# Setup of an attention block in another order: values times Wo first, x's third chunk sooner, the first tile's sums at once

## The edit

No work is added or left out; calls change places on all four engines, and some waits and one PSUM bank are changed to fit.

- On TensorE the first product of Wo and values stands between the two halves of the key turns, the second ahead of the first product of Wq and keys; x's third chunk is turned ahead of `queries(3)` instead of after it; `queries(4)` and the fourth chunk change places.
- On ScalarE `wo_out` and `first_z(1)` move ahead; `xn_high(2)` and `squares(3)` stand between the two `a_high`; `squares(7)` stands ahead of `xn_high(4)`.
- On VectorE `null_values` moves ahead; `xn_whole(2)` comes ahead of `a_low(0)`; `sum_exps(0)` comes ahead of `values_low(6)` and `xn_whole(4)`.
- On GpSimd `normalise(0)` comes ahead of `xn_low(4)`.
- `turn_values(8)` and `turn_values(9)` move from ahead of tile 1's scores to between them (bank 0 instead of 5 for the first), and `turn_x(5)` from ahead of tile 0's turned probabilities to after `queries(8, (0,))`.

```diff
--- before.py
+++ after.py
@@ -353,7 +353,7 @@
         AJ = [(g, k) for g in range(len(VG)) for k in range(DK)]
         JB = [((7, 5), (6, 4))[n % 2] for n in range(len(AJ))]
         VWJ = [(b, m) for m in range(0, KT, 2) for b in range(B)]
-        VW_BANK = (2, 3, 2, 3, 2, 3, 5, 7, 5, 7)
+        VW_BANK = (2, 3, 2, 3, 2, 3, 5, 7, 0, 7)
         QP = [(0, 1), (2, 3), (2, 3)] + [(0, 1)] * (TILES - 3)
         KTB = ((6, 4), (0, 1))
         KBK = ((5, 6), (2, 3))
@@ -611,7 +611,6 @@
             pool.iota(part_i[:, :], pattern=[[0, 1]], base=0, channel_multiplier=1).then_inc(g_iota, 1)
             xn_low(2)
             xn_low(3)
-            xn_low(4)
 
             def gated_parameters():
                 pool.wait_ge(tanh_done, 1)
@@ -632,6 +631,8 @@
                 if t in TURN:
                     xn_low(TURN[t])
                 normalise(t)
+                if t == 0:
+                    xn_low(4)
                 add_attention(t - 2)
             for t in range(TILES, TILES + 2):
                 add_attention(t - 2)
@@ -889,22 +890,22 @@
             squares(0)
             squares(1)
             key_blocks(0)
+            wo_out(0)
             key_blocks(1)
+            later_norm(1)
             squares(2)
-            later_norm(1)
+            first_z(1)
+            wo_out(1)
             a_high(0)
+            xn_high(2)
+            squares(3)
             a_high(1)
-            first_z(1)
-            squares(3)
-            xn_high(2)
-            wo_out(0)
-            wo_out(1)
+            query_norms(0)
             xn_high(3)
-            query_norms(0)
             squares(4)
             wo_out(2)
+            values_out(0)
             wo_out(3)
-            values_out(0)
             values_out(1)
             a_high(2)
             a_high(3)
@@ -924,11 +925,11 @@
             exps(0)
             values_out(6)
             values_out(7)
+            squares(7)
             xn_high(4)
-            norm_x(5)
-            squares(7)
             values_out(8)
             values_out(9)
+            norm_x(5)
 
             for t in range(1, TILES):
                 n = {9: 0, 10: 4, 13: 8, 14: 12}.get(t)
@@ -1294,24 +1295,24 @@
             wq_low(0)
             xn_low(0)
             wq_low(1)
+            null_values()
             key_sums(0)
             key_sums(1)
             xn_whole(1)
             scale_keys()
             sum_squares(0)
-            null_values()
             sum_squares(1)
             later_stats(1)
             later_norm(1)
+            later_roots(1)
             sum_squares(2)
-            later_roots(1)
+            xn_whole(2)
             a_low(0)
-            a_low(1)
-            xn_whole(2)
             sum_squares(3)
             sums_max(0)
+            a_low(1)
+            xn_whole(3)
             later_stats(2)
-            xn_whole(3)
             query_norms(0)
             sum_squares(4)
             later_stats(3)
@@ -1328,14 +1329,14 @@
             later_roots(2)
             values_low(4)
             values_low(5)
-            sum_squares(6)
             scale_scores(0, 0)
             scale_scores(0, 1)
             scale_scores(0, 2)
+            sum_squares(6)
+            sum_exps(0)
             values_low(6)
             values_low(7)
             xn_whole(4)
-            sum_exps(0)
             sum_squares(7)
             values_low(8)
             values_low(9)
@@ -1512,6 +1513,8 @@
                         pe.wait_ge(kb_put, 2 * B)
                     else:
                         pe.wait_ge(squared, i)
+                if 0 in halves and i == TPB:
+                    pe.wait_ge(vw_lo, 9)
                 if 1 in halves and i in (8, 10, 12):
                     pe.wait_ge(xn_full, DK * (6 + (i - 8) // 2))
                 for n in halves:
@@ -1584,10 +1587,9 @@
                 if n == 0:
                     pe.wait_ge(wqT_in, 16)
                     pe.wait_ge(kb_put, 2 * B)
-                    pe.wait_ge(xn_full, DK * 2)
-                elif n in (2, 3):
+                if n < 4:
                     pe.wait_ge(wv_put, 2 * n + 2)
-                elif n >= 4:
+                else:
                     pe.wait_ge(a_lo, 2 * n - 2)
                 for i in range(i0, i0 + pairs):
                     for s in range(2):
@@ -1605,10 +1607,11 @@
                     pe.wait_ge(vb_ready, len(VG))
                     pe.wait_ge(nullv_put, 1)
                     pe.wait_ge(wo_in, 16)
-                if n < 2:
-                    pe.wait_ge(a_lo, 2 * n + 2)
+                    pe.wait_ge(xn_full, DK * 2)
+                elif n == 1:
+                    pe.wait_ge(kb_put, 2)
                 elif n < 4:
-                    pe.wait_ge(wv_put, 2 * n - 2)
+                    pe.wait_ge(a_lo, 2 * n - 2)
                 else:
                     pe.wait_ge(a_lo, 2 * n + 2)
                 for i in range(i0, i0 + pairs):
@@ -1628,8 +1631,10 @@
                 if n < 2:
                     pe.wait_ge(zeroed, 1)
                     pe.wait_ge(xn_full, DK * (n + 3))
-                elif n < 6 or n >= 8:
-                    pe.wait_ge(vw_lo, n - 1)
+                elif n == 8:
+                    pe.wait_ge(squared, TPB)
+                elif n < 6 or n == 9:
+                    pe.wait_ge(vw_lo, min(n - 1, 8))
                 for r in range(2):
                     for k in range(DK):
                         at = D * r + P * k
@@ -1679,7 +1684,7 @@
                 if g == 0:
                     pe.wait_ge(normed, s + 1)
                     if s == 0:
-                        pe.wait_ge(vw_lo, 9)
+                        pe.wait_ge(vw_lo, 7)
                         pe.wait_ge(zeroed, 2)
                         pe.wait_ge(xn_full, DK * 5)
                     for f, after in enumerate((8, 12)):
@@ -1776,19 +1781,19 @@
             queries(0)
             queries(1)
             key_turns(0)
+            wo_times_values(0)
             key_turns(1)
             queries(2)
+            wo_times_values(1)
             wq_times_keys(0)
+            turn_x(2)
+            queries(3)
             wq_times_keys(1)
-            queries(3)
-            wo_times_values(0)
-            turn_x(2)
-            wo_times_values(1)
+            queries(4)
             turn_x(3)
-            queries(4)
             wo_times_values(2)
+            turn_values(0)
             wo_times_values(3)
-            turn_values(0)
             turn_values(1)
             wq_times_keys(2)
             wq_times_keys(3)
@@ -1808,13 +1813,13 @@
             turn_values(7)
             turn_x(4)
             queries(7)
-            turn_values(8)
-            turn_values(9)
 
             for t in range(1, TILES):
                 for g in range(3):
                     scores(t, g)
-                if t in TURN:
+                    if t == 1 and g:
+                        turn_values(7 + g)
+                if t in TURN and t > 1:
                     turn_x(TURN[t])
                 turn_probs(t - 1, 0)
                 turn_probs(t - 1, 1)
@@ -1826,6 +1831,8 @@
                     hidden_tile(n)
                 elif y is not None:
                     project(y)
+                if t == 1:
+                    turn_x(TURN[t])
                 attend(t - 1, 0)
                 turn_probs(t - 1, 2)
                 if n is not None:
```

## The computation

```python
def _L0_xattn_ref(x, context, Wq, Wkv, Wo, null_kv, q_scale, k_scale, ...):
    xn = layer_norm(x, ln_in_g, ln_in_b)
    cn = layer_norm(context, ln_ctx_g, ln_ctx_b)
    q = xn @ Wq
    k, v = jnp.split(cn @ Wkv, 2, axis=-1)
    ...
    k = jnp.concatenate([k, nk], axis=2)
    v = jnp.concatenate([v, nv], axis=2)
    q = l2_normalize(q) * q_scale
    k = l2_normalize(k) * k_scale
    attn = softmax(einsum('bhid,bhkd->bhik', q, k) * SCALE)
    out = einsum('bhik,bhkd->bhid', attn, v)
    out = out.transpose(0, 2, 1, 3).reshape(B, N, INNER) @ Wo
    return layer_norm(out, ln_out_g, ln_out_b)

x = x + tanh(g_xattn[0]) * xattn(_layernorm(x), ctx, ...)
x = x + tanh(g_ffn[0]) * ffn(_layernorm(x), ...)
```

## Where the time went without the edit

| | us |
|---|---|
| median of 3 runs (lowest, highest) | 324.95 (324.6, 326.59) |
| the profiled execution, its own time | 324.64 |
| its span on the core | 322.8 |
| PE busy | 312.6 (97%) |
| DVE busy | 224.2 (69%) |
| ACT busy | 164.7 (51%) |
| POOL busy | 112.2 (35%) |
| chain that ended last | PE 83%, DVE 8%, ACT 5% |

### Profiler output for the unedited kernel

How to read it: one execution, slowest core, us unless ns; L and a number is a source line. 1 busy time by engine, 2 the same in 40 slices (tenths; PEclk the granted TensorE clock), 3 DMA queues, 4 the chain that set the end, 5 groups by cost and what they waited for, 6 DMA issues and landing times.

```text
span 322.8 us, 5118 instructions
## 1 busy us (share of the span) xinstructions
PE 312.6 (97%) x1917; PEld 275.2 (85%) x1917; DVE 224.2 (69%) x517; ACT 164.7 (51%) x346; POOL 112.2 (35%) x117
## 2 busy tenths in 40 slices
PE   6999799989999999999999999999999999999995
PEld 6397588877998899889989799998989998889895
DVE  3499888577788768887797766668675764643690
ACT  3676875955454644655476424335454326541411
POOL 2002110053254346565508715052250522920121
PEclk9999999999999999999999999999999999999999
DMA  7990000052000000000000000000000039000011
GB/s 269 379 316 19 1 2 0 2 168 92 2 0 3 0 0 2 1 3 0 0 3 0 0 2 0 2 0 2 0 2 0 2 78 247 2 2 0 2 65 69
DMA packets 10003, 14.02 MB, mean 43 GB/s; under 512 B 1243, under 2 KB 8825, under 8 KB 9849
## 3 DMA queue, kind: packets, MB, share of 16 engines
q1 hardware_dynamic: 9905, 13.66, 13.1%
q0 software_dynamic: 64, 0.01, 0.0%
q10 hardware_dynamic: 8, 0.00, 0.0%
HBM read 11.58 MB, written 2.10 MB: 42 GB/s over the span
## 4 chain that ended last, share of the span: by engine, by line
PE 83%; DVE 8%; ACT 5%; DMA 1%; issue 1%; ACTq 0%; POOL 0%; POOLq 0%
PE ps L1477 18%; PE ps L1479 17%; PE ps L1478 17%; PE ps L1669 11%; PE ps L1671 6%; PE ps L1692 5%; PE ps L1549 2%; PE ps L1595 2%; DMA rows<-in_L_xattn_ln_ctx_b_dram 1%; DVE xf L1123 1%; PE ps L1707 1%; DVE kn L1237 1%; PE ps L1863 1%; ACT ck L1005 1%; PE ps L1617 1%
## 5 line engine op out<-in xcount | busy, mean ns | idle before, releaser
L576 POOL TENSOR_TENSOR E<-E,small 128x1248 f32<-128x1248 f32 x16 | 36.4, 2275 | 85.1 <-DVE small L1165 85.1
L1669 PE MATMUL ps<-VW,ph 128*128 128x512 f32 x160 | 58.8, 403 | 0.3 <-DVE pl L1207 0.3
L834 ACT ACTIVATE ph<-ps 128x512 fp32r<-128x512 f32 (+1 forms) x48 | 23.5, 526 | 59.3 <-PE ps L1692 59.3
L1671 PE MATMUL ps<-VW,pl 128*128 128x256 f32 x160 | 44.9, 281 | 0.0
L1207 DVE TENSOR_TENSOR pl<-ps,ph 128x512 fp32r<-128x512 f32 (+1 forms) x48 | 27.3, 597 | 19.6 <-ACT ph L834 19.5
L1669 PEld LDWEIGHTS ps<-VW,ph 128*128 128x128 f32 x160 | 30.0, 188 | 7.5 <-issue 0.9
L570 POOL TENSOR_TENSOR xnl<-xf,xnh 128x512 fp32r<-128x512 f32 x7 | 9.9, 1408 | 71.9 <-ACT xnh L770 71.9
L1477 PE MATMUL ps<-A_all,xnh 128*128 128x390 f32 (+1 forms) x96 | 34.1, 355 | 0.0
L1478 PE MATMUL ps<-A_all,xnh 128*128 128x390 f32 (+1 forms) x96 | 33.8, 352 | 0.0
L1479 PE MATMUL ps<-A_all,xnl 128*128 128x390 f32 (+1 forms) x96 | 33.8, 352 | 0.0
L1156 DVE TENSOR_TENSOR E<-ps,small 128x390 f32<-128x390 f32 (+1 forms) x48 | 27.1, 586 | 7.9 <-PE ps L1479 7.3
(11 more groups left out here) (209 smaller groups left out, 767.6 us busy)
## 6 DMA issues: line engine op xcount, KB each, us to landing
Wkv_s<-in_L_xattn_Wkv_dram SPq DMA_DIRECT2D x2, 1024.0 KB, 6.6
resid<-in_x_dram SPq DMA_DIRECT2D x4, 512.0 KB, 7.6
w_c<-in_L_ffn_Wc_dram SPq DMA_DIRECT2D x2, 768.0 KB, 7.8
out_dram<-yo SPq DMA_DIRECT2D x3, 512.0 KB, 8.4
wq_raw<-in_L_xattn_Wq_dram SPq DMA_DIRECT2D x1, 1024.0 KB, 8.2
wqT<-in_L_xattn_WqT_dram SPq DMA_DIRECT2D x1, 1024.0 KB, 11.8
Wo_s<-in_L_xattn_Wo_dram SPq DMA_DIRECT2D x1, 1024.0 KB, 14.3
wp_raw<-in_L_ffn_Wp_dram SPq DMA_DIRECT2D x1, 1024.0 KB, 5.8
```

The source lines that it names most:

```text
L576: pool.tensor_tensor(E[:, t % 2, 0:PACK].rearrange("p (h j) -> p h j", h=HEADS), E[:, t % 2, 0:PACK].rearrange("p (h j) -> p h j", h=HEADS ...
L834: act.activation(ph[:, k0:k1, :], ps[:, BT[n % 2], 0:P * (k1 - k0)].rearrange("p (m t) -> p m t", t=P), ACT.Copy).then_inc(p_hi, 1)
L1669: pe.matmul(ps[:, BV, :], ph[:, m, :], VW[b][:, m, :, :].rearrange("p a c -> p (a c)"), start=m == 0, stop=False)
L1671: mm = pe.matmul(ps[:, BV, 0:D], pl[:, m, :], VWh[b][:, m, :], start=False, stop=m == KT - 1)
```

## Forecast, written ahead of the run

TensorE, busy 97%, was taken as the bound, with only 3.3 us of idle time to win. 324.95 less 0.2 (early) and 0.9 (late) gave 323.9 us, range 322.3 to 325.5.

## Measured

The kernel needs nearly the same time, 0.33% less.

| | before | after |
|---|---|---|
| median, us | 324.95 | 324.08 |
| lowest, us | 324.56 | 323.68 |
| the profiled execution, its own time | 324.64 | 324.1 |
| its span on the core | 322.8 | 322.2 |
| PE busy | 312.6 (97%) | 312.8 (97%) |

The ratio is 0.9967, with a 95% interval from 0.9952 to 0.9982: a gain of about 1.1 us (0.6 to 1.6), or 0.9 us by the medians. The forecast was 323.9 us. In most of the kernels timed here some launches take about 1.6 us longer than the rest (6 of the 20 before, 4 of the 20 after, 6 of 12 with the sums put back, none of 6 with the late edits alone), so a median moves with the mix, and the ratios and the traces say more than the medians do.

The account below looks back on a forecast made before the run.

Parts of the forecast that it names:

- The late part: Around the first tile's softmax: earlier sums and turned values 8 and 9 between the scores gain 0.9 us.
- The two stops of 0.27 and 0.79 us: TensorE's idle around the first tile's softmax: 0.79 goes by earlier sums and normalising, 0.27 by turned values between scores.
- small wait for the low probabilities: Late part: a small wait stays, as ScalarE and VectorE must still finish the last turned values; no size given.
- The early part: Setup from the second key turn to queries(4): net gain 0.2 us, from a loss of 0.5 to a gain of 1.3.
- The 0.59 us wait for the scaled keys: Before the second key turn: one product of Wo and values (1.07 us) fills this TensorE idle time.
- The forecast price: Early part: TensorE stands some 0.9 us for ScalarE's normalisation, and next products wait about 1 us behind ScalarE's late list.
- The way to end slower that it named: Third chunk's turn waits for z, late ScalarE list delays following products: early part loses 2 us, ending at 326.1 us.

Follow-up runs that it names:

- the late edits alone: Kernel before with first tile's sums and normalise(0) earlier, turned values 8, 9, sixth chunk's turn, squares(7), norm_x(5) moved: 323.77 us, ratio 0.9964.
- the early edits alone: Kernel before with only Wo-values products between key turns, third and fourth chunks' turns moved, matching ScalarE and VectorE lists: 325.11 us, ratio 1.0015.

## Review

### Why the prediction was right, and where its terms were not

The change made the kernel 0.33% faster (0.9967, interval 0.9952 to 0.9982; 324.95 to 324.08 us). The main cause is the reordering around the first tile's softmax: with those edits alone the kernel took 323.77 us, a ratio of 0.9964 (0.9951 to 0.9978), while the edits to the setup before it gave 325.11 us alone, a ratio of 1.0015 (0.9994 to 1.0036). Putting the sums of the first tile's exponentials back to their old place in the whole change took the gain away (ratio 1.0015).

**What bounds it: TensorE, and all that can be won is its idle time.** The first half held. TensorE was 97% busy before and after with the same 1,917 matmuls. The prediction added up 3.3 us of idle time as the ceiling and took about a third of it. What was won by the first product of probabilities and values, at 74 us, reached TensorE's last matmul: it and the later turned probabilities came 1.02 to 1.09 us sooner, of which 0.29 us are a shorter wait for a load at the launch's start. The second half was too simple. Idle time is not all that a new order moves: in both parts below the time won or lost differs from the change in idle time.

**The late part: a gain of 0.9 us forecast, 0.94 us measured** between `queries(5)` and the first product of probabilities and values (26.85 us before, 25.91 after). The sums started at 64.59 us, where the exponentials end (64.7 forecast), instead of 67.31. The two stops of 0.27 and 0.79 us went. The "small wait for the low probabilities" was not so small: 0.90 us instead of 0.27. By idle time alone the gain would then be only 0.27 + 0.79 + 0.27 - 0.90 = 0.43 us. So this term was right partly by luck: a wait taken too small and a saving not counted made up for each other.

The other half comes, by the following estimate, from there being one stop instead of three. In a running stream of 512-column matmuls the next starts 0.23 us after the last, though each is recorded as 0.39 us long; the first one after a stop is recorded as 0.47 us, and the next starts 0.31 us after it. A stop in such a stream that is shown as X us idle therefore costs X + (0.39 - 0.23) + (0.31 - 0.23) = X + 0.24 us. With two stops fewer this makes 0.43 + 0.48 = 0.91 us, close to the 0.94 measured. Two runs agree with it. With the sums put back in the whole change, this stretch had one stop of 1.73 us, 0.40 us more idle than the three before, and was still 0.15 us shorter. With ScalarE's high part of the fourth chunk moved back, a stop shown as 0.28 us inside a run of 16 narrower matmuls made that run 0.55 us longer. It is an estimate all the same, as the order of the matmuls in the stretch changed too. The Trainium skill (Perfetto Trace Analysis, Tensor Engine Instruction (MATMUL, LD_WEIGHTS)) says that the end of a TensorE instruction in a profile is estimated, and (TensorE: Matmul & The Clock Gate, Step-by-step: what each phase is for) that the draining of one matmul overlaps the filling of the next; this trace agrees, with 0.39 us recorded at a spacing of 0.23 us.

**The early part: a gain of 0.2 us forecast, a loss of 0.13 us measured** (0.19 us with the early edits alone). The waits went as forecast. The 0.59 us wait for the scaled keys was filled by a product of Wo and values. The low part of the third chunk released TensorE at 38.27 us (38.7 forecast, 40.24 before), and the stop fell from 1.63 to 0.34 us. The forecast price was paid too: 0.96 us for z, the normalised third chunk (0.9 forecast) and 0.40 + 0.32 us for the results of Wo times values, which ScalarE takes out behind the fourth chunk's high part (about 1 us forecast). Idle time thus fell from 2.22 to 2.02 us, as much as the forecast gain, and TensorE still came later. The term was mis-sized, because only idle time was counted.

The rows show two things beyond it. The stop of 0.32 us falls inside a run of 24 products of Wq and keys: that run took 2.38 us from start to next (45.24 to 47.62) against 1.79 for an unbroken one (45.99 to 47.78 before), 0.27 us more than the idle time. And the change puts other matmuls between halves that stood together. The third and fourth product of Wo and values were one run of 24, 1.79 us from start to next (43.18 to 44.97); with the first turned values between them they are two of 12, each 1.00 us to the next (41.60 to 42.60 and 43.18 to 44.18):

```profile
43.18 1.86 PE L1617 MATMUL ps<-VB,Wo_s 64*128 64x156 f32 x24
```

before, and after

```profile
41.60 1.06 PE L1620 MATMUL ps<-VB,Wo_s 64*128 64x156 f32 x12
...
43.18 1.07 PE L1620 MATMUL ps<-VB,Wo_s 64*128 64x156 f32 x12
```

The number of stops alone does not give the 0.13 us: two stops more at 0.24 us each would make a loss of 0.28 us. How the difference of 0.33 us between idle time and time divides is open. The error stayed inside the margin that the prediction gave the term (a loss of 0.5 to a gain of 1.3 us).

**What the prediction did not see: that the late edits need each other.** It added the 0.79 us for the early sums and the 0.27 us for turned values 8 and 9 between the scores as if each stood by itself. With only the sums moved ahead, and GpSimd's normalisation with them, the kernel was slower than before (ratio 1.0032, interval 1.0012 to 1.0051). VectorE's cut of turned values 6 came later, and turned values 8, which used the same PSUM bank and stood ahead of tile 1's scores, held TensorE for 1.41 us; the stop before the turned probabilities stayed at 0.79 us, now for the cut of turned values 8, which had the bank that the turned probabilities need, as VectorE stood 2.60 us for squares that ScalarE made late. In the whole change both waits are gone: turned values 8 and 9 stand between the scores, the first in a bank that is free, and ScalarE makes the squares first. That the sums are needed is shown, as putting them back took the gain away, and that they are not enough; no run tells how much each of the other moves brings.

**The way to end slower that it named,** an early loss of 2 us, did not come: the early stops added up to 2.02 us of idle, less than before, and each lasted at most 0.96 us.

**Was the early gain there to be had?** Only in part. With ScalarE's high part of the fourth chunk moved behind the squares and the product of Wo, the stops of 0.40 and 0.32 us vanished and TensorE stood 0.89 us better at `queries(5)`; at the first product of probabilities and values 0.22 us of it were left, and the timed result (0.9977, interval 0.9958 to 0.9997) is the same as the whole change's. In that run VectorE had no pause from 41.88 to past 56 us and had become the one that releases: 0.59 of the 0.89 us went by the next queries, `queries(6)`, with TensorE standing for VectorE ahead of them. Here too idle time was not all: up to `queries(5)` TensorE had 0.91 us less of it than in the kernel before, in two stops as there, and was only 0.76 us sooner.

### What to carry to other kernels

Count stops and broken runs, not only idle time: on this kernel's TensorE a stop inside a run of like matmuls cost about a quarter of a microsecond beyond the idle that is shown (an estimate for the 512-column stream, measured as 0.27 us twice in narrower runs), so one wait of 0.9 us was better than three that add up to 1.33 by more than the difference. Four short ones of 2.02 us in all, with a run of 24 matmuls split in two at a price of 0.2 us, were no better than two long ones of 2.22. When a step is moved ahead on one engine, list what it pushes back and which PSUM bank that holds; moving the sums alone cost 1 us, and the same move with two turned values re-timed, one in another bank, one chunk's turn moved and one ScalarE call ahead won 1 us. Behind a removed wait look for the engine with no pause in that stretch: here it was VectorE, and it took most of the gain.

### What the runs showed of the hardware that was not expected

**A tiny VectorE instruction can take 1 us beside GpSimd.** In the run with the fourth chunk's high part later, a 128x64 operation on `small` took 1.32 us (44.60 us), its neighbour of the same kind and size 0.23 us. GpSimd's timeline has in the same time:

```profile
44.58 1.27 POOL L570 TENSOR_TENSOR xnl<-xf,xnh 128x512 fp32r<-128x512 f32 x1 [6.27 <-ACT xnh L771]
```

The VectorE instruction began 0.02 us after GpSimd's subtraction and ended 0.07 us after it. In the kernel before the same happened twice: VectorE's timeline has 0.96 us at 39.23 and 1.03 us at 43.54, with GpSimd's subtractions at 38.88 and 43.21, and both ended 0.05 to 0.09 us after the subtraction. The same VectorE instructions are short where GpSimd is idle. The one at 39.23 us took 0.96 to 0.97 us in the three kernels with the old order of the setup, and 0.20 us in the four with the new one, where the subtraction ended about a microsecond ahead of it. The one at 43.54 us took 0.94 to 1.04 us in six kernels and 0.21 us in the run with the fourth chunk's high part later, where it came ahead of the subtraction. VectorE's 128x1024 reduction at 37.99 us, which overlaps the subtraction at 38.88, took 1.21 us as elsewhere. The Trainium skill (SBUF — State Buffer, SBUF: two separate sides) describes a port pair that GpSimd shares with some kinds of VectorE instructions, those with two inputs in SBUF among them, held by one of the two for its whole instruction while the other waits; the rows agree with it. That these instructions are long only beside a GpSimd subtraction is shown, that the port is the reason is not.

**The granted TensorE clock can drop for a few microseconds in one execution and not in the next.** In the profiled execution with only the sums moved, `queries(4)`, which follows the stop of 1.64 us, began at about half the pace: recorded lengths of 0.63 us at a spacing of 0.43 instead of 0.39 at 0.23. The windows view shows granted clocks of 0.78 and 0.79 of full speed (busy us and number of instructions for each engine, then PEclk, DMA share and GB/s), a mean of the lower level, 1.2 GHz, and of the full one, 2.4 GHz:

```profile
38.00:42.00 4.00, 2.36 (x9) 1.84 (x9) 3.97 (x9) 2.43 (x5) 1.27 (x1) 0.78 0.02 4
42.00:46.00 4.00, 4.00 (x27) 3.13 (x27) 1.97 (x5) 2.17 (x5) 1.28 (x1) 0.79 0.00 0
```

It set the rest back by 1.57 us (turned values 0 at 46.54 instead of 44.97 us). The kernel before has the same stop of 1.63 us and kept its clock, so the stop may be a condition, but is not enough. The profiled executions of two other kernels were slower ahead of the first key turn, which came 1.80 us later with the early edits alone and 1.44 us later with the sums put back (27.66 and 27.30 us against 25.86). There 16 matmuls of the context with Wkv took 8.79 and 8.33 us instead of 7.09; the granted clock from 8 to 17 us was 0.81 in the first and is shown as 1.00 in the second.
